# Windowed attention and a linear layer: the first tile loaded in quarters, products of zeros ahead of it, value halves exchanged, implied waits left out

## The edit

- Tile 0 is loaded in four DMAs of 128 tokens, three with semaphores of their own; the statistics of each quarter wait for its load only.
- TensorE first runs nine products of zeros (256 columns, float32) into the value bank, as soon as the zeros are set.
- The value products of half a = 1 come ahead of those of a = 0; only a = 0 waits for s_x2. All of them wait for the four exponentials of the block and for vbd.
- Waits on TensorE that others imply are left out (s_v, s_ot, s_x2, s_onT, s_mt, s_x2T at the places shown).

```diff
--- before.py
+++ after.py
@@ -46,6 +46,7 @@
 SLOTS = 4
 XRING = 8
 UNROLL = 8
+WARM = 9
 
 BATCHES = ((0, 3), (3, 6), (6, 9), (9, 12), (12, 15), (15, 16))
 NB = len(BATCHES)
@@ -181,6 +182,7 @@
         s_lowc = sem("s_lowc")
         s_weff = sem("s_weff")
 
+        s_x0 = [sem(f"s_x0_{j}") for j in range(TJ - 1)]
         s_x1 = [sem(f"s_x1_{i}") for i in range(2)]
         s_st1, s_mv1, s_ve1, s_rs1, s_xn = (sem(n) for n in ("s_st1", "s_mv1", "s_ve1", "s_rs1", "s_xn"))
         s_tr1, s_xnT, s_q, s_kv, s_vt = (sem(n) for n in ("s_tr1", "s_xnT", "s_q", "s_kv", "s_vt"))
@@ -265,7 +267,9 @@
                 sp.dma_start(xt[:, par], x[bass.ds(ld * TILE, TILE), :].rearrange("(j p) f -> p j f", p=P)
                              ).then_inc(s_x1[par], 16)
 
-            load_x(0, 0)
+            for j in range(TJ):
+                sp.dma_start(xt[:, 0, j], x[j * P:(j + 1) * P, :]).then_inc(s_x0[j] if j < TJ - 1 else s_x1[0], 16)
             for dst, src in consts[:EARLY]:
                 sp.dma_start(dst, src).then_inc(s_early, 16)
             load_x(1, 1)
@@ -408,6 +412,10 @@
 
         @block.tensor
         def _(pe):
+            pe.wait_ge(s_zero, 1)
+            for i in range(WARM):
+                pe.matmul(pvbank[:, 1, 0:256], zero[:, 0:P], zero[:, P:P + 256], start=True, stop=True)
             pe.wait_ge(s_early, 16 * EARLY)
 
             def p1(s, u):
@@ -516,13 +524,13 @@
                 mm.then_inc(s_stp, 1)
 
             def times_v(n, u):
-                wait(pe, s_v[u % RING], 16 * (n // RING + 1))
-                for a in range(2):
-                    wait(pe, s_ot, n)
+                wait(pe, s_vbd, n + 1)
+                wait(pe, s_ex, STU * n + PAIRS)
+                for a in (1, 0):
                     if a == 0:
 
                         wait(pe, s_x2, n)
-                    wait(pe, s_ex, STU * n + 2 * (a + 1))
                     for k in range(HG):
                         g = HG * a + k
                         pe.matmul(pvbank[k * VW:(k + 1) * VW, a, 0:256], vm[:, u % RING, g], pm[:, u % 2, g],
@@ -530,7 +538,6 @@
 
             def times_rest(n, u):
                 wait(pe, s_ex, STU * (n + 1))
-                wait(pe, s_vbd, n + 1)
                 for a in range(2):
                     rows = slice(64 * a, 64 * a + 64)
                     pe.matmul(pvbank[:, a, 0:256], vbd[rows, u % 2].rearrange("p g c -> p (g c)"), pr[rows, u % 2],
@@ -557,8 +564,9 @@
                     wait(pe, s_kc, n + 1)
                 s(0)
                 if there(e, BLOCKS):
-                    wait(pe, s_x2, e + 1)
-                    wait(pe, s_onT, e + 1)
+                    if not there(b, BLOCKS):
+                        wait(pe, s_x2, e + 1)
                     for k in range(FC):
                         mm = pe.transpose(trbank[:, k * P:(k + 1) * P], x2[:, p_e, k * P:(k + 1) * P], idf[:])
                     mm.then_inc(s_xtp, 1)
@@ -568,11 +576,11 @@
                 if there(m, BLOCKS):
                     wait(pe, s_mp, m + 1)
                     wait(pe, s_x2T, m - 2)
-                    wait(pe, s_mt, m)
                     pe.transpose(trbank[:, 0:P // 2].bitcast(BF16), mp[:].rearrange("p a c -> p (a c)"),
                                  idb[:]).then_inc(s_mtp, 1)
                 if there(e, BLOCKS):
-                    wait(pe, s_x2T, e + 1)
+                    if not there(m, BLOCKS):
+                        wait(pe, s_x2T, e + 1)
                     wait(pe, s_yl, e)
                     for k in range(FC):
                         mm = pe.matmul(dbank[:, 0:WIDTH], x2T[:, k], wcen[:, k], start=(k == 0), stop=(k == FC - 1))
@@ -580,7 +588,6 @@
                 if there(b, BLOCKS):
                     wait(pe, s_on, b + 1)
                     wait(pe, s_mt, seen(b + 3))
-                    wait(pe, s_x2T, b)
                     for k in range(FC):
                         mm = pe.transpose(trbank[:, k * P:(k + 1) * P], on[:, k], idf[:])
                     mm.then_inc(s_ntp, 1)
@@ -590,7 +597,6 @@
                 s(3)
                 if there(b, BLOCKS):
                     wait(pe, s_onT, b + 1)
-                    wait(pe, s_x2, b)
                     for k in range(FC):
                         mm = pe.matmul(wfbank, onT[:, k], wf[:, k], start=(k == 0),
                                        stop=(k == FC - 1))
@@ -716,9 +722,13 @@
             def p1(s, u):
                 ln, pj, vt, par, sv = s + 2, s, s - 1, u % 2, (u - 1) % SLOTS
                 if there(ln, TILES):
-                    wait(dve, s_x1[par], 16 * (ln // 2 + 1))
+                    first = isinstance(ln, int) and ln == 0
+                    if not first:
+                        wait(dve, s_x1[par], 16 * (ln // 2 + 1))
                     wait(dve, s_mv1, TJ * ln)
                     for j in range(TJ):
+                        if first:
+                            dve.wait_ge(s_x0[j] if j < TJ - 1 else s_x1[0], 16)
                         dve.bn_stats(st1[:, j], xt[:, par, j]).then_inc(s_st1, 1)
                     wait(dve, s_st1, TJ * (ln + 1))
                     wait(dve, s_xn, ln)
```

## What the kernel has to compute

```python
q = (x @ Wq.T).reshape(b, t, 16, 16);  k = x @ Wk.T;  v = x @ Wv.T     # x: layer norm of the input
logits = einsum('btnh,bsh->bnts', q, k) / 4
masked = where(abs(pos[:, None] - pos[None, :]) <= 64, logits, -1e30)
attn = einsum('bnts,bsh->btnh', softmax(masked), v).reshape(b, t, 256) @ Wf.T + bf
x1 = x_in + attn
out = x1 + LN(x1) @ W.T + b + LN(x1) @ (up_aux @ (lora_up @ (lora_down @ down_aux))).T
```

## The kernel as it stood

| what | value |
|---|---|
| time, median of 3 (lowest to highest) | 562.21 us (560.27 to 563.56) |
| the profiled execution: its own time, its span | 562.26 us, 560.4 us |
| TensorE products busy, weight loads busy | 518.9 us (93%), 348.1 us (62%) |
| VectorE, GpSimd, ScalarE busy | 423.8 (76%), 380.0 (68%), 360.7 us (64%) |
| chain that ended last, by engine | PE 79%, issue 7%, POOL 4%, DVE 3%, DMA 3% |

### One profiled run, no edit

One profiled execution on the slowest core, in us unless ns is written; L12 is line 12 of the kernel. 1 busy time (PEld: TensorE's weight loads), 2 busy tenths in 40 slices (PEclk: granted clock), 3 DMA queues, 4 the chain that ended last, 5 costly groups with the idle time before them and its releaser, 6 DMA issues.

```text
span 560.4 us, 16862 instructions
## 1 busy us (share of the span) xinstructions
PE 518.9 (93%) x4700; PEld 348.1 (62%) x4700; DVE 423.8 (76%) x1116; ACT 360.7 (64%) x786; POOL 380.0 (68%) x852
## 2 busy tenths in 40 slices
PE   2999978859999999999999999999999999999995
PEld 2455534435766666777677666666776666677762
DVE  6888857646878877888787877787887788788842
ACT  1666746625776766677677667676777767667752
POOL 1567746744776777777777667777777767777753
PEclk9999979958999999999999999999999999999997
DMA  7599789854656575655556566565755657562211
GB/s 229 173 254 296 227 269 313 267 150 79 136 108 131 127 154 119 125 128 115 132 113 134 114 137 133 118 145 119 140 125 120 145 118 155 115 133 63 61 32 39
DMA packets 144899, 81.11 MB, mean 145 GB/s; under 512 B 101818, under 2 KB 130272, under 8 KB 144864
## 3 DMA queue, kind: packets, MB, share of 16 engines
q1 hardware_dynamic: 144864, 80.69, 60.1%
HBM read 56.12 MB, written 23.76 MB: 143 GB/s over the span
## 4 chain that ended last, share of the span: by engine, by line
PE 79%; issue 7%; POOL 4%; DVE 3%; DMA 3%; SPq 2%; ACT 1%; POOLq 0%; DVEq 0%
PE pvbank L528 12%; PE bank L489 12%; PE qbank L578 11%; PE pvbank L595 11%; PE bank L508 10%; PE pvbank L536 7%; PE qbank L419 3%; PE bank L514 3%; PE qbank L563 3%; PE qbank L585 3%; DMA xt<-in_x 2%; POOL qp L844 2%; POOL rs L835 1%; PE qbank L572 1%; PE bank L442 1%
## 5 line engine op out<-in xcount | busy, mean ns | idle before, releaser
L780 DVE TENSOR_REDUCE mx<-bank 128x3 f32<-128x432 f32 (+1 forms) x384 | 201.0, 552 | 17.8 <-PE bank L489 10.1
L656 ACT ACTIVATE pm<-bank 128x512 f32<-128x512 f32 x256 | 145.8, 600 | 16.3 <-PE bank L508 10.5
L489 PE MATMUL bank<-kg,qs 113*128 113x144 bf16 x1024 | 119.7, 230 | 4.0 <-DVE mx L780 3.5
L489 PEld LDWEIGHTS bank<-kg,qs 113*128 113x128 bf16 x1024 | 82.7, 99 | 39.6 <-issue 22.5
L787 DVE STREAM_TRANSPOSE ot<-pvbank 128x512 f32<-128x512 f32 x64 | 45.9, 717 | 51.9 <-PE pvbank L536 51.9
L508 PE MATMUL bank<-qs,kg 116*128 116x256 bf16 x512 | 78.1, 274 | 5.1 <-DMA qs<-mt 5.0
L528 PE MATMUL pvbank<-pm,vm 128*32 128x256 f32 x1024 | 69.4, 387 | 9.7 <-DVE x L806 2.5
L871 POOL TENSOR_TENSOR mp<-mx,zero 128x16 bf16<-128x16 f32 x64 | 14.2, 222 | 93.0 <-DVE mx L780 93.0
L578 PE MATMUL qbank<-wcen,x2T 128*128 128x256 f32 x256 | 71.5, 402 | 1.0 <-ACT x2T L672 0.9
L595 PE MATMUL pvbank<-wf,onT 128*128 128x256 f32 x256 | 69.0, 392 | 0.5 <-ACT onT L682 0.5
L672 ACT COPY x2T<-qbank 128x256 f32<-128x256 f32 x64 | 23.8, 373 | 70.3 <-PE qbank L563 70.3
(11 more groups left out here) (76 smaller groups left out, 845.7 us busy)
## 6 DMA issues: line engine op xcount, KB each, us to landing
qin<-q_scratch SPq DMA_DIRECT2D x96, 256.0 KB, 4.1
q_scratch<-qp SPq DMA_DIRECT2D x16, 768.0 KB
vm<-v_scratch SPq DMA_DIRECT2D x64, 144.0 KB, 3.2
xt<-in_x SPq DMA_DIRECT2D x16, 512.0 KB, 5.2
xr<-in_x SPq DMA_DIRECT2D x32, 256.0 KB, 4.1
out_y<-ob SPq DMA_DIRECT2D x32, 256.0 KB, 2.4
kt<-k_scratch SPq DMA_DIRECT2D x96, 24.0 KB
k_scratch<-kp SPq DMA_DIRECT2D x16, 96.0 KB
```

Source lines behind the costliest of these rows:

```text
L489: mm = pe.matmul(tile[:, (i - first) * GWIN:(i - first + 1) * GWIN], qs[0:KMASK, u % RING, g, 8 * hp:8 * hp + 8].rearrange("k h q -> k (h ...
L656: act.activation(pm[:, par, 2 * j:2 * j + 2].rearrange("p g c -> p (g c)"), tile[:, :], ACT.Exp, scale=SCALE).then_inc(s_ex, 1)
L780: dve.tensor_reduce(mx[:, u % 2, first:past], sbank[j % 2][:, 0:(past - first) * GWIN].rearrange("p (k c) -> p k c", c=GWIN), AX.X, ALU.ma ...
```

## Measured

New time over old: 0.9696, so faster.

| | before | after |
|---|---|---|
| time, median of 4 | 561.57 us (560.27 to 563.56) | 544.86 us (543.54 to 545.42) |
| ratio, 95% interval | | 0.9696 (0.966 to 0.9732) |
| the profiled execution: time, span | 562.26, 560.4 us | 545.30, 543.4 us |

A forecast was written before the change was run, and what follows sets the result against it. TensorE was taken to bound the second part, at 6.62 us a block. The terms summed as 562.2 - 6.8 (gap ahead of the value products) - 2.0 (start) = 553.4 us; 553.5 us was predicted, range 547.5 to 560.

The forecast's parts named there:

- this place and this mechanism: Ahead of part 2's value products: a = 1 goes first, not waiting for the residual addition; 0.11 us a block, 6.8 us.
- the size of that gap: TensorE's idle stretch ahead of the value products: 0.155 us a block over about 62 blocks, 0.11 us taken as won.
- The other waits left out give nothing: Waits left out elsewhere on TensorE, where its queue shows no gap: given nothing.
- The start wins 2 us: Start: quarter loads and products of zeros win 3.4 us, of which 2 us is kept after delayed loads and later waits.
- The quarter loads: Statistics of tile 0 at the start: only the last quarter's 0.35 us stays behind the last load, about 1 us won.
- The products of zeros: TensorE at the start: if they raise the clock, transposes win 0.9 us and the first query products some 1.5 us.

## Afterwards

### Why the forecast was too small

**The main cause of the gain is the exchange of the value halves.** Alone, in the kernel before, it gave 545.1 us against 561.9 us; the whole change gave 544.9 us. Of the 17.5 us by which part 2, the steps over the 64 blocks, became shorter, the exchange alone gives 13.8 us. The half that does not touch the bank of the output projection no longer waits for VectorE's residual addition. From the first remainder score (the last scores ahead of the value products) to the first value product the time fell from 0.53 to 0.23 us in nearly every block, on the engine that sets the period of a block. The prediction named this place and this mechanism.

**The step that failed is the size of that gap.** It was sized as 0.155 us a block, from the products' idle time (9.6 us over 62 blocks), of which 0.11 us was booked, 6.8 us in all; 0.30 us a block was won, and part 2 became 13.8 us shorter by the exchange alone. Idle time there is counted from the end of the remainder scores' row, and the profile models that end: the row lasts 0.40 us, yet in the changed kernel the value products start 0.23 us after its beginning. About 0.17 us of waiting lay hidden under that row. The weight loads show the wait better: they stood still for 0.38 us ahead of the value products before, and follow on at once now; their idle time over part 2 fell by 19.8 us, from 33.0 to 13.2 us. The Trainium skill, page "Perfetto Trace Analysis", section "Tensor Engine Instruction (MATMUL, LD_WEIGHTS)", says that the end of a product is estimated, from the size of the instruction and a delay for SBUF, and not observed. The trace agrees: the two rows overlap by 0.17 us. The overlap would look the same if the last scores really ran beside the first value products, as both work with weights of 32 columns; no run separates the two. Either way the products' idle time counts too little of the wait.

**"The other waits left out give nothing" was wrong by a few microseconds.** With the halves in the old order, the waits left out and the start changed, the kernel took 553.3 us against 561.9 us. With the exchange the waits add less: part 2 went from 404.4 us with the exchange alone to 400.7 us with both. Ahead of the value products the two are not a sum, since they shorten the same gap: after the addition had ended, TensorE's weight loads began 0.12 us later without, and 0.22 us later with, one more wait behind the one that was held. The 3.7 us that remain beside the exchange lie elsewhere: the commonest step fell from 6.35 to 6.30 us, most of it between the transposed scores and the transposes of the outputs (1.54 to 1.50 us), where three waits were left out and the prediction saw no gap. What a single wait costs is argued, since several were left out at once.

**"The start wins 2 us" was wrong.** With the old start and the rest of the change the kernel took 543.2 us, 1.7 us less than the whole change, and without the products of zeros 542.2 us; the intervals overlap with the changed kernel's, so a loss is likely but not settled, and a gain of 2 us was not there. This miss and the gap's partly cancelled each other in the forecast. The quarter loads did what was said: statistics ended 0.94 us earlier. The products of zeros did not. They were meant to bring TensorE to its higher rate; they took 8.05 us, and the eight transposes behind them took 1.97 us as before, against 1.04 us for the next eight, so TensorE was still at the lower of its levels (1.2 and 2.4 GHz) by these durations, though the clock column of the profile reads 1.00 there. The zeros ended 1.7 us after the normalized tile was there, and held the transposes up. Products of ones over 64 partitions did the same; over 128 partitions they ended at 7.26 us and the transposes took 1.06 us. So the early hour was no obstacle, and over 64 partitions ones did no better than zeros; with ones, 128 partitions made the difference. Zeros over 128 partitions were not run. Nor was the higher rate worth 2 us by the times: with ones over 128 partitions the ratio to the kernel before, measured beside it, was 0.9668, without any such products 0.9656. The Trainium skill, page "TensorE: Matmul & The Clock Gate", section "What's actually happening", says that the half rate is the default and that activity releases it. The run with 128 partitions agrees; 8 us of products over 64 partitions did not release it here, and the measurement decides.

**Part of the gain was given back in a new wait.** Of the 63 steps after, 18 took over 6.45 us, where a clean step took 6.30 us. Six of these come every eight steps, as often as the loop turns; the kernel before has such steps too (about 7.0 us, where a clean one took 6.62 us). In the other twelve TensorE waits, ahead of the transposed scores, for the maxima that a DMA brings into the rows of the queries. In the step before such a wait the DMA queue is full of the loads of keys (issue start us, length us):

```profile
297.05 4.14 SPq L334 DMA_DIRECT2D kt<-k_scratch  x6
...
302.07 0.39 SPq L352 DMA_DIRECT2D vm<-v_scratch  x1
302.51 0.84 SPq L364 DMA_DIRECT2D qs<-mt  x1
```
```profile
305.17 0.33 PEld L516 LDWEIGHTS bank<-qs,kg 116*128 116x128 bf16 x4 [0.39 <-issue]
305.18 0.61 PE L516 MATMUL bank<-qs,kg 116*128 116x256 bf16 x4 [0.21 <-DMA qs<-mt]
```

TensorE's products stood idle for 3.7 us in these twelve waits, and the mean step is 6.36 us, 0.06 us above the clean one, where the kernel before lies 0.02 us above: 2 to 4 us in all. After 140 us the kernel before has none of these waits; with the exchange alone they come to 3.5 us, with the waits left out alone to 0.5 us, so they grow as the step gets shorter. That the key loads are to blame is read from the trace, not tested.

### What to carry to other kernels

When a gap on TensorE is to be priced, look at the idle time of the weight loads and at the distance from start to start, not only at the idle time of the products: the rows of products hid more than half of this wait. Where work of two banks waits for one event that concerns only one of them, put the other bank's work first; that one line gave 13.8 of the 17.5 us in part 2, and the waits left out without it 9.3 us. Do not price waits at nothing because no gap shows. Before products are added to raise TensorE's rate, look in the trace at whether the durations of the next ones fall.

### What was not expected of the hardware

- Nine float32 products of 256 columns over 64 partitions, back to back for 8.05 us, did not bring TensorE to its higher rate, with zeros or with ones; nine of ones over 128 partitions took 5.92 us, and the transposes after them ran at the higher rate (1.06 us in place of 1.97 us).
- Between the end of VectorE's addition and the first weight load that waited for it lay 0.12 us, or 0.22 us with one more wait behind it; several waits were left out at once.
- Where TensorE's rows showed no gap, a stretch with three waits fewer took 1.50 us in place of 1.54 us.
